# A graph attention layer on one core: SBUF buffers placed at multiples of 512 bytes, and two buffers made one

## The chip, the cores and the metric

The kernel runs on one core of a Trainium2 chip. The metric is the device time of one execution in microseconds (us), lower is better. The kernel before took 824.68 us (median of 3 runs, 822.72 to 824.89).

## What is computed

```python
N = 4096; D = 256; scale = 1 / sqrt(D)
x_bar = mean(x, axis=0)
lQ, lK, lV = masked_x @ Wlq, x @ Wlk, x @ Wlv + blv
gQ, gK, gV = masked_x @ Wgq, x_bar @ Wgk, x_bar @ Wgv + bgv
es, eV     = masked_x @ Wes, masked_x @ Wev + bev
local = where(adj, lQ @ lK.T * scale, -1e9)          # 4096 x 4096
glob  = gQ @ gK.T * scale                            # one per row
m     = max(rowmax(local), glob, es)
le, ge, ee = exp(local - m), exp(glob - m), exp(es - m)
den   = sum(le) + ge + ee
res   = le / den @ lV + ge / den * gV + ee / den * eV
out   = layernorm(x + max(res, masked_x))            # over D, eps 1e-5
```

Everything is float32. `adj` is 4096 x 4096 bytes. The reference is computed in full precision, and the kernel keeps it by splitting each matmul operand into a high and a low part in the format fp32r.

## The kernel before, in words

Each engine has its own program, and the engines meet at semaphores. The preparation (L254 to L790) turns `x` into the keys `kt_hi`, `kt_lo` (for each partition 2 x 4096 columns each) and the values `val` (32 chunks of 256 columns of the high part beside 256 of the low one); these stay in SBUF for the whole run. Then 32 tiles of 128 query rows follow, two in a loop body. A tile's work is cut into 8 slots j, one for each block of 512 keys:

- **TensorE (PE)**: a slot is `scores` (6 matmuls of 512 columns; stationary `mt_hi`, `mt_lo`, moving `kt_hi`, `kt_lo`) and `weigh_values` (12 matmuls of 256 columns; stationary `pt_hi`, `pt_lo`, moving `val`) for an earlier tile. All of them are issued by `three_passes`, so their lines are L433, L434 and L435. At j = 6 come 6 matmuls with `we_hi`, `we_lo`.
- **VectorE (DVE)**: adds the mask to the scores and takes the maximum (`mask_scores`, L823), transposes 32 x 32 squares of the exponentials (`turned`, L853), makes `pt_lo` (L860), and does the row ends: `own_part` (L845, at j = 7), `add_values`, `reconstruct`, `moments`, and `normalise` (L901, at j = 5), which writes the result rows `y`.
- **ScalarE (ACT)**: exponentials (L653) and `pt_hi` (L664).
- **GpSimd (POOL)**: turns the bytes of `adj` into a bias (L373), and does `shared_part` for each tile: `by_gv` = gv times one scalar (L382), `by_bev` = bev times another (L384), and their sum into `by_gv` (L389), for which `own_part` waits; then the inverse deviation (L395, L398).
- **SyncE (SP)**: issues all DMAs in an order written out by hand: the squares go out to DRAM (`spare<-turned`) and come back (`score<-spare`), `adj`, `masked_x` and `x` are loaded, and the store of `y` (L339) is the last in a tile.

In the slot of tile T the DVE runs `normalise` for tile T - 3, and GpSimd runs `shared_part` for tile T - 1. `y` has one buffer: `normalise` waits until the store before has landed (`out_stored`, which is raised by 16 once ahead of all stores).

The buffers of SBUF are laid out in the order in which they are declared, each beginning where the one before ends, rounded up to 32 bytes; the buffers of the preparation share their room with those that are declared after `prep.close()`. The first buffer of the kernel begins at byte 16512 of each partition, 128 past a multiple of 512.

Of the kernel before, what the change touches and what calls it, by code (L numbers as in the profile page):

```python
# [6 lines left out]
F32 = mybir.dt.float32  # L7
F32R = mybir.dt.float32r
U8 = mybir.dt.uint8
# [3 lines left out]
P = 128  # L13
N = 4096
D = 256
C = D // P
TILES = N // P
PAIRS = TILES // 2
KEYS = 512
BLOCKS = N // KEYS  # L20
SUB = KEYS // P
EDGES = (0, 2, 4, 6, 8)
PIECES = len(EDGES) - 1
# [5 lines left out]
MOVES = 16 * QUADS  # L29
SPLIT_LAG = 5  # L30
VALUE_LAG = 6
SCALE = D ** -0.5
MASKED = 1.0e9
LOWEST = -3.0e38
# [7 lines left out]
def back(i, par, n):  # L42

    return i - (n + 1 - par) // 2, (par - n) % 2


def exists(i):

    return not isinstance(i, int) or 0 <= i < PAIRS


def at_least(engine, semaphore, value):

    if not isinstance(value, int) or value > 0:
        engine.wait_ge(semaphore, value)


def piece_keys(piece):
    return slice(EDGES[piece] * KEYS, EDGES[piece + 1] * KEYS)
# [7 lines left out]
def behind(i, par, j, lag):  # L67

    return back(i, par, 1 if j >= lag else 2) + ((j - lag) % BLOCKS,)


def keep_apart(engine):

    engine.nop(nofuse=True)


def gnn_resnorm(nc, x, adj, masked_x, wlq, wlk, wlv, blv, wgq, wgk, wgv, bgv, wes, wev, bev, out):
# [15 lines left out]
    with ExitStack() as ctx:  # L93
        def sb(name, shape, dt, where=ctx):
            return where.enter_context(nc.sbuf_tensor(name, shape, dt))

        def sem(name):
            return ctx.enter_context(nc.semaphore(name))


        kt_hi = sb("kt_hi", [P, C, N], F32R)
        kt_lo = sb("kt_lo", [P, C, N], F32R)
        val = sb("val", [P, N // P, 2 * D], F32R)
        ident = sb("ident", [P, P], F32)
        we_hi = sb("we_hi", [P, C, D + 2], F32R)
        we_lo = sb("we_lo", [P, C, D + 2], F32R)
        bev_all = sb("bev_all", [P, D], F32)
        gv = sb("gv", [P, D], F32)
        small = sb("small", [P, 16], F32)
        neg_max = [small[:, k:k + 1] for k in range(2)]  # L110
        den, rden = small[:, 2:3], small[:, 3:4]
        mean_var = small[:, 4:6]
# [29 lines left out]
        gk = sb("gk", [P, C], F32, prep)  # L142
        prep.close()
        score = [sb(f"score{k}", [P, N], F32) for k in range(2)]
        tops = [sb(f"tops{k}", [P, 2 + BLOCKS], F32) for k in range(2)]
        parts = [sb(f"parts{k}", [P, PIECES + 2], F32) for k in range(2)]
        own = sb("own", [P, D], F32)
        by_gv = sb("by_gv", [P, D], F32)
        by_bev = sb("by_bev", [P, D], F32)
        acc = sb("acc", [P, D], F32)  # L150
        y = sb("y", [P, D], F32)
        pt_hi = [sb(f"pt_hi{k}", [P, KEYS], F32R) for k in range(2)]
        pt_lo = [sb(f"pt_lo{k}", [P, KEYS], F32R) for k in range(2)]
        turned = sb("turned", [P, PIECES, QUADS, RUN], F32)
        fin_in = sb("fin_in", [P, 2, D], F32)

        ps = ctx.enter_context(nc.psum_tensor("ps", [P, 8, KEYS], F32))

# [23 lines left out]
        out_stored = sem("out_stored")  # L182
# [22 lines left out]
        shared_ready = sem("shared_ready")  # L205
# [148 lines left out]
        @block.gpsimd  # L354
        def _(gp):
            gp.memset(ident[:], 0.0).then_inc(consts_ready, 1)
            gp.wait_ge(consts_ready, 1)
            gp.affine_select(out=ident[:], in_=ident[:], compare_op=ALU.not_equal, fill=1.0, base=0,
                             pattern=[[-1, P]], channel_multiplier=1).then_inc(consts_ready, 1)
            gp.memset(minus_half[:], -0.5).then_inc(consts_ready, 1)  # L360


            def bias(i, par, piece):
                t = 2 * i + par
                if piece % HALF == 0:
                    gp.wait_ge(adj_loaded[piece // HALF], 16 * (t + 1))
                cols = piece_keys(piece)
                if not isinstance(i, int) or i > 0:
                    gp.wait_ge(pt_ready, BLOCKS * (t - 2) + EDGES[piece + 1])
                elif piece == 0 and par == 0:  # L370
                    gp.wait_ge(k_split, BLOCKS)
                keep_apart(gp)
                gp.tensor_scalar(score[par][:, cols], adj_in[:, cols], -1.0, MASKED,  # L373
                                 ALU.add, ALU.mult).then_inc(bias_ready, 1)

            def shared_part(i, par):

                t = 2 * i + par
                gp.wait_ge(ge_ready, t + 1)
                at_least(gp, own_ready, t)  # L380
                keep_apart(gp)
                gp.tensor_scalar(by_gv[:], gv[:], parts[par][:, PIECES:PIECES + 1], None,  # L382
                                 ALU.mult).then_inc(gv_scaled, 1)
                gp.tensor_scalar(by_bev[:], bev_all[:], parts[par][:, PIECES + 1:PIECES + 2], None,  # L384
                                 ALU.mult).then_inc(bev_scaled, 1)
                gp.wait_ge(gv_scaled, t + 1)
                gp.wait_ge(bev_scaled, t + 1)
                keep_apart(gp)
                gp.tensor_tensor(by_gv[:], by_gv[:], by_bev[:], ALU.add).then_inc(shared_ready, 1)  # L389

            def inverse_deviation(i, par):
                t = 2 * i + par
                gp.wait_ge(mean_ready, t + 1)
                keep_apart(gp)
                gp.tensor_scalar(var_eps[:], mean_var[:, 1:2], EPS, 1.0, ALU.add,  # L395
                                 ALU.mult).then_inc(var_ready, 1)
                gp.wait_ge(var_ready, t + 1)
                gp.tensor_tensor(rstd[:], var_eps[:], minus_half[:], ALU.pow).then_inc(rstd_ready, 1)  # L398

            def tile(i, par):  # L400
                ni, npar = back(i, par, -1)
                pi, ppar = back(i, par, 1)
                fi, fpar = back(i, par, 3)
                if exists(i):
                    bias(i, par, 1)
                    bias(i, par, 2)
                if exists(pi):
                    shared_part(pi, ppar)
                if exists(i):
                    bias(i, par, 3)  # L410
                if exists(fi):
                    inverse_deviation(fi, fpar)
                if exists(ni):
                    bias(ni, npar, 0)

            bias(0, 0, 0)
            for i in range(2):
                tile(i, 0)
                tile(i, 1)
            with gp.Fori(2, PAIRS - 1) as i:  # L420
                tile(i, 0)
                tile(i, 1)
            for i in (PAIRS - 1, PAIRS):
                tile(i, 0)
                tile(i, 1)
            tile(PAIRS + 1, 0)
# [3 lines left out]
        def _(pe):  # L430
# [115 lines left out]
            def transpose_weights(i, par, g):  # L546
                u = 2 * BLOCKS * i + BLOCKS * par + g
                if g in EDGES:
                    pe.wait_ge(exp_ready, PIECES * (2 * i + par) + EDGES.index(g) + 1)
                if g >= 2:  # L550
                    pe.wait_ge(pt_ready, u - 1)
                for k in range(SUB):
                    last = pe.transpose(ps[:, T_BANK + g % 2, k * P:(k + 1) * P],  # L553
                                        score[par][:, g * KEYS + k * P:g * KEYS + (k + 1) * P],
                                        ident[:])
                last.then_inc(t_ready, 1)
# [25 lines left out]
            def slot(i, par, j):  # L582
# [3 lines left out]
                if exists(ti) and is_last(ti, tpar):  # L586
                    transpose_weights(ti, tpar, g)
                vi, vpar, g = behind(i, par, j, VALUE_LAG)
                if exists(vi):
# [101 lines left out]
        def _(dve):  # L691
# [25 lines left out]
            def step(ins):  # L717

                steps[0] += 1
                ins.then_inc(prep_dve, 1)  # L720
                dve.wait_ge(prep_dve, steps[0])
# [36 lines left out]
            def k_lo(b):  # L758
# [7 lines left out]
            a_psum = ps[:, 7, :].rearrange(two, c=C)  # L766
            step(dve.tensor_scalar(a_hi[:], a_psum, SCALE, None, ALU.mult))
            step(dve.scalar_tensor_tensor(a_lo[:], a_psum, SCALE, a_hi[:].bitcast(F32), ALU.mult,
                                          ALU.subtract))
# [28 lines left out]
            def global_key(j):  # L798
# [6 lines left out]
                if j == 4:  # L805
                    dve.wait_ge(prep_pe, 4)
                    step(dve.tensor_scalar(raw["we"][:, :, D:D + 1], ps[:, 4, C:2 * C].rearrange(
                        "p (c n) -> p c n", n=1), SCALE, None, ALU.mult))
                    step(dve.tensor_copy(we_hi[:], raw["we"][:]))
# [86 lines left out]
            def normalise(i, par):  # L896

                t = 2 * i + par
                dve.wait_ge(rstd_ready, t + 1)
                dve.wait_ge(out_stored, 16 * (t + 1))  # L900
                dve.tensor_scalar(y[:], acc[:], mean_var[:, 0:1], rstd[:], ALU.subtract,  # L901
                                  ALU.mult).then_inc(y_ready, 1)

# [85 lines left out]
```

## Time and profile before

| | |
|---|---|
| median of 3 runs | 824.68 us (822.72 to 824.89) |
| the profiled execution | 824.39 us, its span 822.6 us |
| PE busy | 803.1 us (98%) |
| DVE busy | 657.5 us (80%) |
| ACT busy | 338.8 us (41%) |
| POOL busy | 253.7 us (31%) |
| mean granted TensorE clock | 0.994 of full speed |
| DMA | 170.32 MB in 152965 packets |

The span runs from the first to the last instruction; the profiled execution's time is 1.8 us more than its span. A busy PE means that some matmul is under way; since matmuls overlap, the distance from the start of one to the start of the next tells its pace, and the duration shown does not.

### The profile page before, as it was taken

What the parts mean: (1) busy time and instruction counts of PE and PEld (TensorE: products, weight loads), DVE (VectorE), ACT (ScalarE), POOL (GpSimd) and SP (SyncE); (2) the same over time, 40 slices, a digit from 0 to 9 for tenths busy, and PEclk for the clock granted to TensorE, in tenths of its full rate; (3) what the DMA queues carried; (4) which work ended last, traced back from release to release, by engine and by line L of the source; (5) the groups of instructions that cost most, each with busy time, mean ns of one, the idle gap of its engine ahead of it and who ended that gap; (6) DMA issues with size and microseconds to landing.
All of it is one profiled execution on the core that took longest, in us unless ns stands there. A gap on an engine that the chain in (4) does not pass through costs nothing.

```text
span 822.6 us, 16982 instructions
## 1 busy us (share of the span) xinstructions
PE 803.1 (98%) x5224; PEld 727.7 (88%) x5224; DVE 657.5 (80%) x1373; ACT 338.8 (41%) x593; POOL 253.7 (31%) x295
## 2 busy tenths in 40 slices
PE   6999899999999999999999999999999999999996
PEld 5898799999999999899999999999999999999986
DVE  3777678889888888888888888888898888888864
ACT  1441344444444334444444433444444343444451
POOL 0003143323233333333223333333323333333220
PEclk9999999999999999999999999999999999999999
DMA  7211787677878787787878788786778788887731
GB/s 223 77 51 39 212 259 226 217 219 229 226 216 236 230 252 237 214 240 210 232 208 234 225 248 249 228 234 216 222 217 224 215 236 249 240 235 220 219 84 33
DMA packets 152965, 170.32 MB, mean 207 GB/s; under 512 B 46832, under 2 KB 128880, under 8 KB 152944
## 3 DMA queue, kind: packets, MB, share of 16 engines
q1 hardware_dynamic: 152944, 170.06, 71.3%
q8 instruction: 11, 0.18, 0.1%
q14 instruction: 10, 0.08, 0.0%
HBM read 100.80 MB, written 69.21 MB: 207 GB/s over the span
## 4 chain that ended last, share of the span: by engine, by line
PE 94%; DVE 2%; DMA 2%; SPq 1%; ACT 1%; issue 1%; POOL 0%; POOLq 0%; DVEq 0%; ACTq 0%
PE ps L433 31%; PE ps L435 31%; PE ps L434 31%; DMA x_in<-in_x_dram 1%; PE ps L457 1%; SPq L262 0%; PE ps L553 0%; DMA score<-spare 0%; DMA spare<-turned 0%; DVE kt_lo L761 0%; DVE pt_lo L860 0%; ACT score L653 0%; ACT pt_hi L664 0%; DVE turned L853 0%; SPq L299 0%
## 5 line engine op out<-in xcount | busy, mean ns | idle before, releaser
L373 POOL TENSOR_SCALAR score<-adj_in 128x1024 f32<-128x1024 uint8 x128 | 135.6, 1060 | 517.0 <-DVE pt_lo L860 408.9
L664 ACT ACTIVATE pt_hi<-score 128x512 fp32r<-128x512 f32 x248 | 156.3, 631 | 327.7 <-PE ps L435 319.2
L433 PE MATMUL ps<-val,pt_hi 128*128 128x256 f32 x1024 | 286.3, 280 | 4.1 <-DVE pt_lo L860 4.1
L435 PE MATMUL ps<-val,pt_lo 128*128 128x256 f32 x1024 | 284.7, 278 | 0.0
L434 PE MATMUL ps<-val,pt_hi 128*128 128x256 f32 x1024 | 284.1, 277 | 0.0
L823 DVE CUSTOM_DVE_ANT_0 score<-ps,score 128x512 f32<-128x512 f32 x256 | 173.7, 679 | 89.6 <-PE ps L435 87.3
L433 PEld LDWEIGHTS ps<-val,pt_hi 128*128 128x128 f32 x1024 | 192.5, 188 | 16.4 <-DVE pt_lo L860 5.3
L433 PE MATMUL ps<-kt_hi,mt_hi 128*128 128x512 f32 x512 | 203.0, 396 | 0.0
L435 PE MATMUL ps<-kt_hi,mt_lo 128*128 128x512 f32 x512 | 202.6, 396 | 0.0
L434 PEld LDWEIGHTS ps<-val,pt_hi 128*128 128x128 f32 x1024 | 193.2, 189 | 10.5
L434 PE MATMUL ps<-kt_lo,mt_hi 128*128 128x512 f32 x512 | 201.8, 394 | 0.0
L435 PEld LDWEIGHTS ps<-val,pt_lo 128*128 128x128 f32 x1024 | 192.5, 188 | 0.0
L860 DVE TENSOR_TENSOR pt_lo<-score,pt_hi 128x512 fp32r<-128x512 f32 x248 | 183.9, 742 | 6.6 <-ACT pt_hi L664 6.4
L853 DVE STREAM_TRANSPOSE turned<-score 128x1024 f32<-128x1024 f32 x124 | 153.8, 1241 | 21.4 <-ACT score L653 21.4
L653 ACT ACTIVATE score<-score,small 128x1024 f32<-128x1024 f32 x128 | 145.6, 1138 | 0.0
L435 PEld LDWEIGHTS ps<-kt_hi,mt_lo 128*128 128x128 f32 x512 | 96.3, 188 | 22.8
L434 PEld LDWEIGHTS ps<-kt_lo,mt_hi 128*128 128x128 f32 x512 | 97.0, 189 | 11.8
L433 PEld LDWEIGHTS ps<-kt_hi,mt_hi 128*128 128x128 f32 x512 | 96.4, 188 | 11.9
L650 ACT ACTIVATE parts<-tops,small 128x2 f32<-128x2 f32 x32 | 9.5, 296 | 94.8 <-DVE small L831 94.8
L384 POOL TENSOR_SCALAR by_bev<-bev_all,parts 128x256 f32<-128x256 f32 x32 | 40.1, 1254 | 0.0
L382 POOL TENSOR_SCALAR by_gv<-gv,parts 128x256 f32<-128x256 f32 x32 | 29.9, 934 | 15.2 <-DVE own L845 7.4
L389 POOL TENSOR_TENSOR by_gv<-by_gv,by_bev 128x256 f32<-128x256 f32 x32 | 23.6, 738 | 4.4
(88 smaller groups left out, 587.7 us busy)
## 6 DMA issues: line engine op xcount, KB each, us to landing
spare<-turned SPq DMA_DIRECT2D x124, 512.0 KB, 3.8
score<-spare SPq DMA_DIRECT2D x496, 128.0 KB, 3.9
adj_in<-in_adj_dram SPq DMA_DIRECT2D x64, 256.0 KB, 4.4
x_in<-in_x_dram SPq DMA_DIRECT2D x8, 512.0 KB, 3.8
m_in<-in_L_gnn_masked_x_dram SPq DMA_DIRECT2D x64, 64.0 KB, 3.3
fin_in<-in_L_gnn_masked_x_dram SPq DMA_DIRECT2D x32, 128.0 KB, 3.5
fin_in<-in_x_dram SPq DMA_DIRECT2D x32, 128.0 KB, 4.5
out_dram<-y SPq DMA_DIRECT2D x32, 128.0 KB, 3.4
```

Source lines behind the costliest of these rows:

```text
L373: gp.tensor_scalar(score[par][:, cols], adj_in[:, cols], -1.0, MASKED, ALU.add, ALU.mult).then_inc(bias_ready, 1)
L382: gp.tensor_scalar(by_gv[:], gv[:], parts[par][:, PIECES:PIECES + 1], None, ALU.mult).then_inc(gv_scaled, 1)
L384: gp.tensor_scalar(by_bev[:], bev_all[:], parts[par][:, PIECES + 1:PIECES + 2], None, ALU.mult).then_inc(bev_scaled, 1)
L389: gp.tensor_tensor(by_gv[:], by_gv[:], by_bev[:], ALU.add).then_inc(shared_ready, 1)
L433: pe.matmul(o, w_hi, m_hi, start=start, stop=False, skip_group_check=True)
L434: pe.matmul(o, w_hi, m_lo, start=False, stop=False, skip_group_check=True)
L435: return pe.matmul(o, w_lo, m_hi, start=False, stop=stop, skip_group_check=True)
L653: act.activation(score[par][:, cols], score[par][:, cols], ACT.Exp, bias=neg_max[par][:], accum_out=parts[par][:, piece:piece + 1]).then_i ...
L664: act.activation(by_squares(pt_hi[g % 2][:]), transposed(par, g, is_last(i, par)), ACT.Copy).then_inc(pt_hi_ready, 1)
L823: dve.tensor_tensor_reduce(mine, ps[:, S_BANK + j % S_BANKS, :], mine, 1.0, LOWEST, ALU.add, ALU.max, tops[par][:, 2 + j:3 + j]).then_inc( ...
L853: dve.transpose(turned[:, piece].rearrange("p b (k q) -> p k b q", q=B), score[par][:, piece_keys(piece)].rearrange("p (k b q) -> p k b q" ...
L860: dve.tensor_tensor(by_squares(pt_lo[g % 2][:]), transposed(par, g, is_last(i, par)), by_squares(pt_hi[g % 2][:].bitcast(F32)), ALU.subtra ...
```

## The change

What it does:

- `small`, `tops`, `parts` and 128 unused bytes (`room`) are declared first, so that `kt_hi` and all that follow begin at multiples of 512 bytes. `we_hi` and `we_lo` (2064 bytes each) go to the end, with 480 unused bytes between them.
- `by_bev` is no buffer of its own any more: GpSimd writes its second product into `y`. For that GpSimd waits, ahead of it, until the store of tile t - 3 has landed; and `normalise` of tile t waits until `shared_part` of tile t + 2 is done.

```diff
+FIRST_ROOM, SECOND_ROOM = 128, 480
...
+        small = sb("small", [P, 16], F32)
+        tops = [sb(f"tops{k}", [P, 2 + BLOCKS], F32) for k in range(2)]
+        parts = [sb(f"parts{k}", [P, PIECES + 2], F32) for k in range(2)]
+        sb("room", [P, FIRST_ROOM], U8)
         kt_hi = sb("kt_hi", [P, C, N], F32R)
         kt_lo = sb("kt_lo", [P, C, N], F32R)
         val = sb("val", [P, N // P, 2 * D], F32R)
         ident = sb("ident", [P, P], F32)
-        we_hi = sb("we_hi", [P, C, D + 2], F32R)
-        we_lo = sb("we_lo", [P, C, D + 2], F32R)
...
-        small = sb("small", [P, 16], F32)
...
         score = [sb(f"score{k}", [P, N], F32) for k in range(2)]
-        tops = [sb(f"tops{k}", [P, 2 + BLOCKS], F32) for k in range(2)]
-        parts = [sb(f"parts{k}", [P, PIECES + 2], F32) for k in range(2)]
         own = sb("own", [P, D], F32)
         by_gv = sb("by_gv", [P, D], F32)
-        by_bev = sb("by_bev", [P, D], F32)
         acc = sb("acc", [P, D], F32)
         y = sb("y", [P, D], F32)
+        by_bev = y
...
         fin_in = sb("fin_in", [P, 2, D], F32)
+        we_hi = sb("we_hi", [P, C, D + 2], F32R)
+        sb("more_room", [P, SECOND_ROOM], U8)
+        we_lo = sb("we_lo", [P, C, D + 2], F32R)
...
                                  ALU.mult).then_inc(gv_scaled, 1)
+                at_least(gp, out_stored, 16 * (t - 1))
+                keep_apart(gp)
                 gp.tensor_scalar(by_bev[:], bev_all[:], parts[par][:, PIECES + 1:PIECES + 2], None,
...
                 dve.wait_ge(out_stored, 16 * (t + 1))
+                dve.wait_ge(shared_ready, min(t + 3, TILES) if isinstance(t, int) else t + 3)
                 dve.tensor_scalar(y[:], acc[:], mean_var[:, 0:1], rstd[:], ALU.subtract,
```

Where the buffers begin, in bytes past a multiple of 512, by the sizes and the rule above:

| buffers | role | before | after |
|---|---|---|---|
| kt_hi, kt_lo, val | moving in the tiles | 128 | 0 |
| mt_hi, mt_lo | stationary | 256 | 0 |
| pt_hi, pt_lo | stationary | 448 | 0 |
| we_hi / we_lo | moving at j = 6 | 128 / 160 | 0 / 0 |
| xs_hi, xs_lo | stationary and moving in the preparation | 256 | 0 |
| wv_hi, wv_lo | moving in the preparation | 256 | 0 |
| adj_in, m_in, x_in, score | filled by DMAs | 256 | 0 |
| turned, fin_in, own, by_gv, acc, y | | 448 | 0 |
| ident / bev_all, gv | | 128 / 192 | 0 |

The order of instructions on PE, ACT and SP is the same. On GpSimd the new wait stands on the second product. This is the even tile of the loop body before, and then with the change (`waits` names the semaphores that a row waits for):

```order
L369 REGISTER_ALU [waits adj_loaded1]
L373 TENSOR_SCALAR score<-adj_in 128x1024 [waits pt_ready]
L382 TENSOR_SCALAR by_gv<-gv,parts 128x256 [waits ge_ready,own_ready]
L384 TENSOR_SCALAR by_bev<-bev_all,parts 128x256
L389 TENSOR_TENSOR by_gv<-by_gv,by_bev 128x256 [waits gv_scaled,bev_scaled]
```

```order
L372 REGISTER_ALU [waits adj_loaded1]
L376 TENSOR_SCALAR score<-adj_in 128x1024 [waits pt_ready]
L385 TENSOR_SCALAR by_gv<-gv,parts 128x256 [waits ge_ready,own_ready]
L56 REGISTER_ALU
L389 TENSOR_SCALAR y<-bev_all,parts 128x256 [waits out_stored]
L394 TENSOR_TENSOR by_gv<-by_gv,y 128x256 [waits gv_scaled,bev_scaled]
```

The three instructions of `shared_part` stand in the same order; one register instruction, which works out the value to wait for, and one wait have come between the first and the second. On DVE the row that writes `y` has a third wait. This is the odd tile of the loop body with what stands around that row, before and then with the change:

```order
L704 ISA [waits mt_ready]
L705 CAST mt_hi<-m_in 128x256 [waits s_ready]
L706 REGISTER_ALU
L707 TENSOR_TENSOR mt_lo<-m_in,mt_hi 128x256 [waits mt_hi_ready]
L901 TENSOR_SCALAR y<-acc,small 128x256 [waits out_stored,rstd_ready]
L818 REGISTER_ALU
```

```order
L709 ISA [waits mt_ready]
L710 CAST mt_hi<-m_in 128x256 [waits s_ready]
L711 REGISTER_ALU
L712 TENSOR_TENSOR mt_lo<-m_in,mt_hi 128x256 [waits mt_hi_ready]
L906 REGISTER_ALU [waits out_stored,rstd_ready]
L907 TENSOR_SCALAR y<-acc,small 128x256 [waits shared_ready]
L823 REGISTER_ALU
```

One register instruction has come ahead of the row; in the even tile it is the same.

## Rows read from the trace of the kernel before

**Rows 1.** The page, shares of the span by engine, and the chain by engine.

```profile
PE 803.1 (98%) x5224; PEld 727.7 (88%) x5224; DVE 657.5 (80%) x1373; ACT 338.8 (41%) x593; POOL 253.7 (31%) x295
...
PE 94%; DVE 2%; DMA 2%; SPq 1%; ACT 1%; issue 1%; POOL 0%; POOLq 0%; DVEq 0%; ACTq 0%
```

**Rows 2.** Waits between 102 and 768 us, one of seven: us in total, times, longest.

```profile
DVE score L823 <- PE ps L435: 79.5, 130, 1.6
```

**Rows 3.** Windows: us, then busy by engine (instructions), PEclk, DMA share, GB/s.

```profile
216.85:239.95 23.10, 23.10 (x153) 21.00 (x151) 19.50 (x43) 9.79 (x18) 7.93 (x9) 1.00 0.77 229
239.95:262.80 22.85, 22.85 (x152) 20.71 (x151) 18.99 (x42) 9.70 (x18) 7.90 (x9) 1.00 0.81 229
721.27:744.39 23.12, 23.12 (x153) 21.00 (x152) 19.51 (x43) 9.80 (x18) 7.93 (x9) 1.00 0.78 229
102.27:767.24 664.97, 664.97 (x4352) 603.17 (x4351) 556.40 (x1199) 282.72 (x494) 229.80 (x260) 1.00 0.79 229
```

**Rows 4.** Window at 99 us, the columns of rows 3.

```profile
98.20:99.90 1.70, 1.70 (x8) 1.51 (x8) 0.76 (x2) 0.63 (x1) 0.00 (x0) 0.50 1.11 265
```

**Rows 5.** Timeline of PE at 99 us: start us, shown us, instruction.

```profile
99.00 0.63 PE L433 MATMUL ps<-kt_hi,mt_hi 128*128 128x512 f32 x1
99.43 0.63 PE L434 MATMUL ps<-kt_lo,mt_hi 128*128 128x512 f32 x1
```

**Rows 6.** The same at 406 us: the first matmuls of a slot, and of the next.

```profile
405.78 0.39 PE L433 MATMUL ps<-kt_hi,mt_hi 128*128 128x512 f32 x1
406.01 0.39 PE L434 MATMUL ps<-kt_lo,mt_hi 128*128 128x512 f32 x1
...
407.18 0.28 PE L433 MATMUL ps<-val,pt_hi 128*128 128x256 f32 x1
407.30 0.28 PE L434 MATMUL ps<-val,pt_hi 128*128 128x256 f32 x1
...
408.55 0.39 PE L433 MATMUL ps<-kt_hi,mt_hi 128*128 128x512 f32 x1
```

**Rows 7.** The same at 225 us, a slot of the tile that begins at 216.85 us.

```profile
225.22 0.40 PE L433 MATMUL ps<-kt_hi,mt_hi 128*128 128x512 f32 x1
...
227.08 0.28 PE L434 MATMUL ps<-val,pt_hi 128*128 128x256 f32 x1
227.20 0.28 PE L435 MATMUL ps<-val,pt_lo 128*128 128x256 f32 x1
...
228.03 0.40 PE L433 MATMUL ps<-kt_hi,mt_hi 128*128 128x512 f32 x1
```

**Rows 8.** The same in the preparation: values, then keys.

```profile
46.03 0.28 PE L434 MATMUL ps<-wv_lo,xs_hi 128*128 128x256 f32 x1
46.15 0.28 PE L435 MATMUL ps<-wv_hi,xs_lo 128*128 128x256 f32 x1
...
48.02 0.39 PE L433 MATMUL ps<-xs_hi,a_hi 128*128 128x512 f32 x1
48.25 0.39 PE L434 MATMUL ps<-xs_lo,a_hi 128*128 128x512 f32 x1
```

**Rows 9.** Timeline of POOL at 409 us.

```profile
411.10 1.25 POOL L384 TENSOR_SCALAR by_bev<-bev_all,parts 128x256 f32<-128x256 f32 x1
412.49 0.74 POOL L389 TENSOR_TENSOR by_gv<-by_gv,by_bev 128x256 f32<-128x256 f32 x1
```

**Rows 10.** Timeline of DVE at 418 us.

```profile
417.92 0.41 DVE L901 TENSOR_SCALAR y<-acc,small 128x256 f32<-128x256 f32 x1
418.64 0.69 DVE L823 CUSTOM_DVE_ANT_0 score<-ps,score 128x512 f32<-128x512 f32 x1 [0.31 <-PE ps L435]
```

**Rows 11.** Timeline of SP's queue at 399 us, and landings in the view of tile y.

```profile
399.21 0.47 SPq L339 DMA_DIRECT2D out_dram<-y  x1
...
DMA to landing us min/median/max: 1.7/3.4/5.7
```

**Rows 12.** Timeline of DVE at the end.

```profile
820.04 0.41 DVE L901 TENSOR_SCALAR y<-acc,small 128x256 f32<-128x256 f32 x1 [1.02 <-POOL small L398]
```

## The prediction

> **What bounds the kernel now.** I read the busy times first, then the chain of waits, the waits of the steady part, windows of single tiles, and last the timeline of PE, matmul by matmul. PE is busy for 98% of the span and 94% of the chain that ends last runs through it [rows 1]. In the steady part nothing holds PE up: between 102 and 768 us the view of waits has seven entries, none of them PE's, while DVE waited for PE 130 times, 79.5 us in all [rows 2]. So a tile costs what its matmuls cost. Tile 8 takes 22.85 us at a granted clock of 1.00, and the 29 tiles from tile 2 on take 664.97 us [rows 3]. The time after the change is therefore decided by one thing, the pace of PE's matmuls; all else must first get past idle time of another engine.
>
> That pace has a part that is not explained by the columns. At 99 us the granted clock is 0.50, the level of 1.2 GHz [rows 4], and matmuls of 512 columns start 0.43 us apart [rows 5]: one column per cycle (512 / 1.2 GHz = 0.427) and nothing more. At the level of 2.4 GHz one column per cycle would be 0.213 us for 512 columns and 0.107 for 256, a slot 6 x 0.213 + 12 x 0.107 = 2.56 us. The slot at 405.78 us takes 2.77: its six large matmuls 1.40 us (0.233 each) and its twelve small ones 1.37 us (0.114 each) [rows 6]. The excess, 0.21 us in each of 256 slots, is 54 us of the run. It shows only at the full clock, so something beside the array, as the reading of an operand, gives slightly less than the array could take. And it moves without any change of address: in tile 7 a slot takes 2.81 us, with small matmuls 0.12 apart [rows 7], and whole tiles take 23.10 or 23.12 us, though tile 8 between them takes 22.85 [rows 3].
>
> **The change part by part.**
>
> *The second product goes into y.* GpSimd's instruction (1.25 us) reads and writes as many bytes as before. It gets one register instruction and one wait, for a store whose issue began at 399.21 us and which lands after 5.7 us at the most, so by 404.9 [rows 11]; the product begins at 411.10 [rows 9], 6.2 us later. The wait is always met, and the register work, some 0.1 us, shifts the sum from 412.49 to about 412.6. Queued behind it is a bias that may not start before a `pt_lo` of DVE, which comes later still.
>
> *The third wait of normalise.* It asks for the sum that ends at 412.49 + 0.74 = 413.23 us [rows 9], and `normalise` begins at 417.92 [rows 10]: 4.7 us of cover, met again. The register instruction costs DVE up to 0.1 us a tile; behind it stands the masking of the next scores, for which DVE then sat idle 0.31 us until PE had made them [rows 10]. This idle time hides it; without it, it would cost 32 x 0.1 = 3.2 us only if PE were in turn waiting for DVE, and it is not [rows 2]. At the very end there is no cover: the last `normalise` (820.04 us) is on the chain [rows 12]. There its wait is for a value long reached: I take 0.1 us, between nothing and 0.2.
>
> *Small buffers first, unused bytes.* They issue nothing. Nothing in the trace separates DVE, ACT or DMA by the start of a buffer, so from the trace I bound this by what those engines could give: they are off the path in the steady part, and lie on the chain with 2% (DVE), 2% (DMA) and 1% (ACT) [rows 1]. A tenth of 5% of 823 us is 4 us either way as an outer bound; I take 0.
>
> *The placement of PE's operands.* The moving `kt` and `val` go from 128 past a multiple of 512 to 0, the stationary ones from 256 and 448 to 0. This is the unknown. Its nearest rows are those of the preparation, where both operands stood at 256: keys 0.23 us apart, values 0.12 [rows 8]. The large matmuls have the same pace at 256 as at 128 (0.233), which says that the start does not matter; the small ones are 0.006 slower than 0.114, but `val` itself shows 0.12 at unmoved addresses in tile 7 [rows 7]. I take no change. What remains is how many tiles fall into the slow form. Had all 29 the pace of tile 8, they would take 29 x 22.85 = 662.65, so that form costs 2.3 us now, nine tiles at 0.25. None left gives -2.3 us; all 29 slow give 29 x 0.25 - 2.3 = +4.9.
>
> Sum against the profiled execution, 824.39 us (its span 822.6 and 1.8 around it): 0 + 0.1 + 0 + 0 = 824.5 us. The median of the runs shown is 824.68, 0.3 above that execution, so the two agree; I give 824.5. For this likeliest case alone the range is 822.0 to 829.0.
>
> The Trainium skill has a rule that bears on the largest unknown. In "SBUF — State Buffer", section "SBUF: two separate sides", it says that TensorE has ports of its own on SBUF and never waits for another engine there. By that rule placing buffers apart from those of other engines can give nothing, and PE's excess is between its own two reads or within one; the trace agrees so far as tile 7 and tile 8 do the same work beside them and only PE's pace differs.
>
> **The rivals.**
>
> *A, faster: the start past a boundary costs PE a little in each matmul.* 256 columns are 1024 bytes of a partition. From 128 past a multiple of 512 they cross two boundaries, from 0 only one; 512 columns cross four, and then three. If the excess is a price per boundary, it is (0.114 - 0.107) / 2 = 3.5 ns by the small matmuls and (0.233 - 0.213) / 4 = 5 ns by the large ones. Each slot then gains 12 x 3.5 + 6 x 5 = 72 ns, 256 slots 18.4 us, and the preparation (192 small, 96 large) about 1.6: 824.5 - 20 = 804.5 us. For it: the excess is about twice as large for twice the bytes or more. Against it: a price per byte gives that too, and starts at 128 and 256, which cross equally often, are the only ones that the trace has, so it can't decide. Should the boundary also spoil the reads that follow, the whole excess of 54 us would go: 770.5 us.
>
> The Trainium skill, "TensorE: Matmul & The Clock Gate", section "Back-to-back issue gap", gives N / 2.4 + 2.5 ns for matmuls back to back. By it a slot would be 6 x 215.8 + 12 x 109.2 = 2605 ns, an estimate, and 256 slots 42 us less than now, 782 us; the trace is above that rule everywhere at the full clock, and this form of A is where the rule would end.
>
> *B, slower: equal starts make PE's two reads collide.* PE reads the stationary operand of the next matmul while it streams the moving one. In the preparation both start at 256, and the small matmuls are 0.12 apart throughout [rows 8], against 0.114 where they start at 448 and 128 [rows 6]. The change gives all operands the same start. Then 3072 small matmuls cost 0.006 us more, less what is slow already (2.3 us): +16 us, 840.5 us. It decides against the kernel from 0.8 ns a matmul. Against it: `val` shows 0.12 also at unequal starts [rows 7], and large ones at equal starts are not slower.
>
> *C, slower: a late store.* If stores landed over 6.2 us later than now, GpSimd would hold the product back, `normalise` would wait on it, and behind `normalise` all masking of scores and so PE. Each us beyond 6.2 + 4.7 + 0.31 costs 32 us in the run, about 856. The longest landing is 5.7 us [rows 11]; next to nothing speaks for it.
>
> *D: placement means nothing to any engine* is the forecast itself.
>
> **How the numbers follow.** A measurement of this kernel can tell 0.3% from no change, 2.5 us. Forecast (no change of pace): 0.50; of it 0.43 within 0.3%, 0.03 faster and 0.04 slower by the tiles in the slow form. A: 0.30, with 0.04 in it for the whole excess or most of it. B, in full or in part: 0.16. C: 0.02. The remaining 0.02 lies near no change. So faster 0.33, same 0.45, slower 0.22. The range has to take in A, since 0.30 can't be left out: it goes from 803 to 829, and leaves out most of B, C and the far form of A, under 0.2.
>
> **What would show it.** Right: six large and twelve small matmuls of a steady slot again in 2.77 us, a tile in 22.85 us or 0.25 more, PE without a wait between 102 and 768 us; `y` by GpSimd beginning about 11 us into the tile with no wait for the store, and `normalise` none for `shared_ready`. A shows as small matmuls at 0.110 and large ones at 0.228; B as small ones at 0.12 in all tiles; C as a wait of GpSimd for `out_dram`. A slot of another length with none of PE's waits would make the forecast wrong at the term that I set to 0.

## The result

The changed kernel took 835.51 us (median of 6 runs, 834.46 to 837.65) against 824.78 us (6 runs) for the kernel before: 1.0133 times as long, 95% interval 1.0115 to 1.0152. It is 10.7 us slower, where no change was forecast.

The page of the changed kernel looks as before: the span is 834.9 us, and PE has grown with it from 803.1 to 815.5 us busy [rows 1], while DVE's busy time went from 657.5 to 658.5 only.

```profile
PE 815.5 (98%) x5224; PEld 742.3 (89%) x5224; DVE 658.5 (79%) x1373; ACT 339.6 (41%) x593; POOL 255.0 (31%) x295
...
PE 94%; DVE 2%; DMA 2%; SPq 1%; ACT 1%; issue 0%; POOL 0%; POOLq 0%; DVEq 0%; ACTq 0%
```

So PE is still what bounds it, and it is PE that has become slower. Windows of tiles 7 and 8 and of tiles 2 to 30 together, with the columns of [rows 3]:

```profile
220.25:243.53 23.28, 23.28 (x152) 21.21 (x151) 19.69 (x43) 9.85 (x18) 7.95 (x9) 1.00 0.75 220
243.53:266.81 23.28, 23.28 (x152) 21.22 (x151) 18.94 (x42) 9.69 (x18) 7.95 (x9) 1.00 0.81 226
103.85:778.97 675.12, 675.12 (x4352) 615.21 (x4351) 557.42 (x1199) 283.49 (x494) 231.00 (x260) 1.00 0.77 225
```

Every tile now takes 23.28 us, odd or even. The 29 tiles took 664.97 us before and take 675.12: 0.35 us more per tile, 11.2 us for 32 tiles. PE has no wait here either; the view of waits between 102 and 780 us again has seven entries, with DVE waiting more for PE than before (79.5 us in [rows 2]):

```profile
DVE score L828 <- PE ps L440: 88.4, 131, 1.9
```

The timeline of PE tells which matmuls: the first slot of tile 15, to be read against [rows 6].

```profile
406.49 0.40 PE L438 MATMUL ps<-kt_hi,mt_hi 128*128 128x512 f32 x1
406.72 0.40 PE L439 MATMUL ps<-kt_lo,mt_hi 128*128 128x512 f32 x1
...
407.88 0.28 PE L438 MATMUL ps<-val,pt_hi 128*128 128x256 f32 x1
407.99 0.28 PE L439 MATMUL ps<-val,pt_hi 128*128 128x256 f32 x1
...
409.31 0.40 PE L438 MATMUL ps<-kt_hi,mt_hi 128*128 128x512 f32 x1
```

The six large matmuls take 1.39 us (1.40 before), the twelve small ones 1.43 (1.37 before), 0.12 us apart. That is the whole loss. Averaged over the 216 slots of tiles 2 to 28, by the starts in the timeline, the twelve small ones went from 1.380 us (the slow tiles of before are in that mean) to 1.431, and the six large ones from 1.396 to 1.388. Over 256 slots that is 13 us more and 2 us less.

The two new waits cost nothing in these rows. GpSimd's two products and their sum, in the timeline of POOL, then `normalise` and the masking behind it in that of DVE, and the landing of the stores in the view of the tile `y`:

```profile
416.52 0.93 POOL L385 TENSOR_SCALAR by_gv<-gv,parts 128x256 f32<-128x256 f32 x1
417.43 1.31 POOL L389 TENSOR_SCALAR y<-bev_all,parts 128x256 f32<-128x256 f32 x1
418.88 0.74 POOL L394 TENSOR_TENSOR by_gv<-by_gv,y 128x256 f32<-128x256 f32 x1
```

```profile
424.37 0.41 DVE L907 TENSOR_SCALAR y<-acc,small 128x256 f32<-128x256 f32 x1
425.19 0.69 DVE L828 CUSTOM_DVE_ANT_0 score<-ps,score 128x512 f32<-128x512 f32 x1 [0.42 <-PE ps L440]
```

```profile
DMA to landing us min/median/max: 1.7/3.4/6.4
```

The second product starts right behind the first one, with no idle time noted. The sum ends at 419.62 us, 4.75 us ahead of `normalise` (4.7 before), and DVE still sits idle behind `normalise` until PE has the scores, 0.42 us (0.31 in [rows 10]).

### The profile page after: what moved, and what is told of

It is laid out like the page before. It is cut to its first block, busy times and chain, and to the rows that moved or that the text cites. A ratio compares the mean times of both kernels' runs of the same rounds, so it can differ in the third digit from the quotient of the medians.

```text
span 834.9 us, 17051 instructions
## 1 busy us (share of the span) xinstructions
PE 815.5 (98%) x5224; PEld 742.3 (89%) x5224; DVE 658.5 (79%) x1373; ACT 339.6 (41%) x593; POOL 255.0 (31%) x295
## 4 chain that ended last, share of the span: by engine, by line
PE 94%; DVE 2%; DMA 2%; SPq 1%; ACT 1%; issue 0%; POOL 0%; POOLq 0%; DVEq 0%; ACTq 0%
PE ps L438 31%; PE ps L439 31%; PE ps L440 31%; DMA x_in<-in_x_dram 1%; PE ps L462 1%; DMA score<-spare 0%; PE ps L558 0%; SPq L265 0%; DMA spare<-turned 0%; DVE kt_lo L766 0%; DVE pt_lo L865 0%; ACT score L658 0%; ACT pt_hi L669 0%; SPq L302 0%; DVE turned L858 0%
## 5 line engine op out<-in xcount | busy, mean ns | idle before, releaser
L438 PE MATMUL ps<-val,pt_hi 128*128 128x256 f32 x1024 | 290.1, 283 | 4.5 <-DVE pt_lo L865 4.5
L440 PE MATMUL ps<-val,pt_lo 128*128 128x256 f32 x1024 | 290.2, 283 | 0.0
L439 PE MATMUL ps<-val,pt_hi 128*128 128x256 f32 x1024 | 289.8, 283 | 0.0
L438 PEld LDWEIGHTS ps<-val,pt_hi 128*128 128x128 f32 x1024 | 195.8, 191 | 16.2 <-DVE pt_lo L865 5.7
L439 PEld LDWEIGHTS ps<-val,pt_hi 128*128 128x128 f32 x1024 | 195.8, 191 | 9.7
L440 PE MATMUL ps<-kt_hi,mt_lo 128*128 128x512 f32 x512 | 200.0, 391 | 0.0
L440 PEld LDWEIGHTS ps<-val,pt_lo 128*128 128x128 f32 x1024 | 195.8, 191 | 0.0
L389 POOL TENSOR_SCALAR y<-bev_all,parts 128x256 f32<-128x256 f32 x32 | 41.5, 1296 | 0.0
L394 POOL TENSOR_TENSOR by_gv<-by_gv,y 128x256 f32<-128x256 f32 x32 | 23.6, 739 | 4.4
```

The costliest lines, as they stand in the source:

```text
L438: pe.matmul(o, w_hi, m_hi, start=start, stop=False, skip_group_check=True)
L439: pe.matmul(o, w_hi, m_lo, start=False, stop=False, skip_group_check=True)
L440: return pe.matmul(o, w_lo, m_hi, start=False, stop=stop, skip_group_check=True)
```

## The experiments

PE's two operands are named by how far they start from each other: "pt - val" and "mt - kt" are the start of the stationary buffer less that of the moving one, the remainder to 512. The kernel before has 320 and 128, the changed one 0 and 0. `kt` and `val` have the same remainder in every run, and a buffer that is moved changes its distance to all the others at once, to `we_hi` and `we_lo` too; the two names stand for the pairs that meet most often. All runs are timed against the kernel before on the same chip. In the kernels made from the changed one, all but `after_all128` leave out the 480 unused bytes between `we_hi` and `we_lo` to make room, so that `we_lo` starts at 32, unless its place is given.

### The waits and the shared buffer alone

From the kernel before, with the two new waits of the change and this:

```diff
-        by_bev = sb("by_bev", [P, D], F32)
+        sb("gap", [P, D], F32)
         acc = sb("acc", [P, D], F32)
         y = sb("y", [P, D], F32)
+        by_bev = y
```

> The layout of before, byte for byte (1024 unused bytes stand where by_bev was), with the second product in y and the two new waits. Theory R (the pace of the small matmuls hangs on how far apart the stationary pt and the moving val start, by their distance past multiples of some size): as before, 824 to 826 us, small matmuls 0.114 apart. Rival W (the waits or the shared buffer shift DVE and GpSimd and with them PE's pace): about 835 us, small matmuls 0.120.

Measured: 822.97 us, ratio 0.9999 (0.9987 to 1.0012). Windows of tiles 16 and 17:

```profile
422.52:445.38 22.86, 22.86 (x153) 20.73 (x152) 18.91 (x42) 9.70 (x18) 7.90 (x9) 1.00 0.82 229
445.38:468.25 22.87, 22.87 (x152) 20.72 (x151) 19.57 (x43) 9.78 (x18) 7.90 (x9) 1.00 0.77 230
```

The shared buffer and its waits are worth nothing that can be told from 0.1% either way, and theory W is out. All of the loss is the layout's.

### All buffers 128 bytes on

```diff
-FIRST_ROOM, SECOND_ROOM = 128, 480
+FIRST_ROOM, SECOND_ROOM = 256, 480
```

> The changed kernel with all buffers moved on by 128 bytes: val and pt both start 128 past a multiple of 512, distance 0. Theory R: 835 us, small matmuls 0.120, since only the distance counts. Rival A (the start of val at 128, as before, is what makes it fast): 824 to 826 us. Rival P (what counts is where pt starts): either.

Measured: 836.05 us, 1.0154 (1.0136 to 1.0173). Tiles 16 and 17:

```profile
428.62:451.90 23.28, 23.28 (x153) 21.21 (x152) 18.93 (x42) 9.69 (x18) 7.94 (x9) 1.00 0.84 227
451.90:475.18 23.28, 23.28 (x153) 21.22 (x152) 19.67 (x43) 9.86 (x18) 7.93 (x9) 1.00 0.78 223
```

Each tile takes what it takes in the changed kernel. `val` starts here where it starts in the kernel before, and it doesn't help. Theory A (the start of the moving operand) is out.

### The pt buffers alone, both ways

From the changed kernel, pt moved to 320, as below; and from `share_only`, with `gap` left out and 192 bytes ahead and 832 behind instead, pt moved to 128, onto the start of `val`:

```diff
+        sb("ahead", [P, 320], U8)
         pt_hi = [sb(f"pt_hi{k}", [P, KEYS], F32R) for k in range(2)]
         pt_lo = [sb(f"pt_lo{k}", [P, KEYS], F32R) for k in range(2)]
+        sb("behind", [P, 192], U8)
```

> The changed kernel, with the four pt buffers alone moved from 0 to 320 past a multiple of 512; val stays at 0, so the distance of the two is 320, as it was before the change (448 - 128). Theory R: small matmuls 0.114 apart again, 824 to 826 us. Rival A (what counts is where the moving operand starts, 0 against 128): 0.120 stays, 835 us. Rival W: 835 us.

> The layout of before with the shared buffer, and the four pt buffers alone moved from 448 to 128 past a multiple of 512, where val starts too: distance 0. acc and y move by a multiple of 512. Theory R: slow, 834 to 837 us, small matmuls 0.120. Rivals A and W's opposite (start of val alone, or nothing but the waits): as share_only.

Measured: `after_pt320` 828.92 us, 1.0060 (1.0041 to 1.0079); `share_pt128` 835.19 us, 1.0136 (1.0116 to 1.0156). Tiles 16 and 17 of the first, tile 16 of the second:

```profile
427.72:450.80 23.08, 23.08 (x152) 21.03 (x151) 18.93 (x42) 9.70 (x18) 7.92 (x9) 1.00 0.81 232
450.80:473.83 23.03, 23.03 (x152) 20.97 (x151) 19.57 (x43) 9.82 (x18) 7.91 (x9) 1.00 0.77 223
```

```profile
428.37:451.65 23.28, 23.28 (x153) 21.22 (x152) 18.94 (x42) 9.71 (x18) 7.94 (x9) 1.00 0.82 231
```

With the layout of before and no operand of PE moved but pt, the full loss is there: 23.28 us a tile. So the place of pt against the others makes it. That it is the distance to val is argued: pt and val are what the small matmuls read, and it is these that are slower. But the way back is only half as long: with pt apart again a tile takes 23.08 or 23.03 us, not 22.85. Theory R as I had put it was incomplete. (`we_lo` also went from 0 to 32 in `after_pt320`; that alone brings nothing back, as `after_pt256` below has it at 32 too and takes 835.67 us.)

### mt as well

mt gets unused bytes ahead of it too, 128 in the first kernel and 320 in the others; `score`, `xs`, `a`, `wv`, `own` to `y` move along with it.

```diff
+        sb("ahead_mt", [P, 128], U8)
         mt_hi = [sb(f"mt_hi{k}", [P, C, P], F32R) for k in range(2)]
```

> After the run with pt alone at 320, half of the loss was back and half not (small matmuls 0.118 apart). Here kt and val stay at 0, mt goes to 128 and pt to 320: both distances, mt - kt = 128 and pt - val = 320, are those of before, while no absolute start is. Theory R2 (the distances of all pairs that PE reads in turn count, mt's too): small matmuls 0.114, 822 to 825 us. Rival R1 (only pt - val counts, and the rest of the loss comes from val's start at 0): 828 to 830 us, 0.118.

> The same with mt at 320 too, so all four stationary buffers of the tiles stand 320 from what they meet. R2 with a price for each pair: large matmuls as before or better, small ones 0.114, 819 to 825 us. R1: 828 to 830 us.

> The fourth corner: mt at 320, pt at 0, kt and val at 0. With both at 0 the time was 835.5 us, with pt alone moved 829, with both moved 822. If the two prices add, mt alone gives 835.5 - 7 = 828.5 us. If mt's distance only decides in which form the small matmuls run once pt is apart from val, it gives nothing here: 834 to 836 us, small matmuls 0.120.

Measured: `mt128_pt320` 823.22 us, 0.9999 (0.9989 to 1.0008); `mt320_pt320` 822.06 us, 0.9987 (0.9973 to 1.0001); `mt320_pt0` 835.93 us, 1.0155 (1.0133 to 1.0177). Tiles 16 and 17 of the first two, tile 16 of the third:

```profile
423.85:446.70 22.85, 22.85 (x152) 20.71 (x151) 18.89 (x42) 9.69 (x18) 7.89 (x9) 1.00 0.84 226
446.70:469.58 22.88, 22.88 (x152) 20.73 (x151) 19.59 (x43) 9.79 (x18) 7.88 (x9) 1.00 0.83 232
```

```profile
423.47:446.27 22.80, 22.80 (x152) 20.66 (x151) 18.89 (x42) 9.70 (x18) 7.89 (x9) 1.00 0.84 228
446.27:469.14 22.87, 22.87 (x153) 20.70 (x151) 19.61 (x43) 9.79 (x18) 7.89 (x9) 1.00 0.80 231
```

```profile
429.45:452.74 23.29, 23.29 (x153) 21.08 (x151) 18.94 (x42) 9.71 (x18) 7.96 (x9) 1.00 0.85 229
```

The first has the distances of before and no start of before: kt and val at 0, score at 128, turned at 0. It has the tiles of before, 22.85 and 22.88 us. All of PE's operands in the tiles stand 128 bytes lower in it than in the kernel before, `we_hi` and `we_lo` too, so here, as in `after_all128`, a common move changes nothing: distances count, and the starts of the other buffers count for nothing that can be measured. Which distance of mt counts, that to kt or that to we, these runs don't separate, as mt moved against both.

The third kernel shows that the two prices don't add: with pt and val both at 0, moving mt gives nothing in the sum, and the 828.5 us for additive prices missed by 7. It does change both kinds of matmul. A slot of its tile 16, from the timeline of PE:

```profile
433.67 0.28 PE L439 MATMUL ps<-val,pt_hi 128*128 128x256 f32 x1
...
435.09 0.40 PE L439 MATMUL ps<-kt_hi,mt_hi 128*128 128x512 f32 x1
...
436.49 0.28 PE L439 MATMUL ps<-val,pt_hi 128*128 128x256 f32 x1
```

The small ones take 1.42 us and the large ones 1.40. By the mean over 216 slots the small ones gained 0.014 us on the changed kernel (1.417 against 1.431) and the large ones lost 0.016 (1.404 against 1.388). So the 0.120 a small matmul that was expected here was 0.118, though pt and val start alike.

### How far apart

pt alone at other places in the changed kernel (mt - kt is 0), and pt at 448 with mt at 320:

> The changed kernel with pt alone at 64. If the distance counts by its remainder to 128 or to 256 (320 leaves 64 for both), this equals pt at 320: 828 to 830 us, 0.118. If the whole distance to 512 counts, anything up to 836 us.

> The changed kernel with pt alone at 256. If the remainder to 128 or 256 counts, this equals distance 0: 835 us, 0.120. If the remainder to 512 counts, it is as fast as or faster than at 320: 829 us or less.

> The changed kernel with pt alone at 128. Distances 64 and 320 gave the same, and so did 0 and 256, so the distance counts by its remainder to 128 or to 256. If to 128, this equals distance 0: 835 us, small matmuls 0.120. If to 256, it is a new point: between 822 and 835 us; that mt at 128 from kt was as good as at 320, and better than at 0, speaks for 256.

> The changed kernel with pt alone at 32. If two reads collide within stretches of 64 bytes, 32 is as bad as 0, 835 us; if the price falls off with the distance, it lies between 829 and 835 us.

> mt at 320, pt at 448, kt and val at 0. 448 leaves 64 to 128 and 192 to 256. If a remainder of 64 to 128 is what a fast small matmul needs: 821 to 830 us, small matmuls in one of the two forms (0.114, 0.118), never 0.120. If the remainder to 256 counts: anything.

| run | pt - val | mt - kt | us | ratio to before |
|---|---|---|---|---|
| changed kernel | 0 | 0 | 835.51 | 1.0133 |
| after_pt32 | 32 | 0 | 832.65 | 1.0109 (1.0087 to 1.0131) |
| after_pt64 | 64 | 0 | 828.53 | 1.0057 (1.0039 to 1.0075) |
| after_pt128 | 128 | 0 | 837.01 | 1.0176 (1.0153 to 1.0199) |
| after_pt256 | 256 | 0 | 835.67 | 1.0151 (1.0133 to 1.0170) |
| after_pt320 | 320 | 0 | 828.92 | 1.0060 (1.0041 to 1.0079) |
| mt320_pt448 | 448 | 320 | 834.63 | 1.0145 (1.0124 to 1.0167) |
| mt320_pt320 | 320 | 320 | 822.06 | 0.9987 (0.9973 to 1.0001) |

Tiles 16 and 17 with pt at 64, and tile 16 with pt at 128:

```profile
426.63:449.71 23.08, 23.08 (x152) 21.03 (x151) 18.93 (x42) 9.70 (x18) 7.92 (x9) 1.00 0.83 229
449.71:472.74 23.03, 23.03 (x153) 20.97 (x151) 19.57 (x43) 9.82 (x18) 7.91 (x9) 1.00 0.75 226
```

```profile
429.23:452.57 23.34, 23.34 (x152) 21.27 (x151) 18.92 (x42) 9.69 (x18) 7.94 (x9) 1.00 0.80 230
```

The tiles with pt at 64 are those with pt at 320, to 0.01 us, and the times with 0 and 256 agree too. 128 is the worst, 23.34. So 64 and 320 go together and 0 and 256; 448, which leaves 64 to 128 as they do but 192 to 256, does not. The remainder of the distance to 256 orders all of them, and of the five tried (0, 32, 64, 128, 192) only 64 is good; 192 was tried in one kernel, beside mt at 320. 32 lies between 0 and 64. For pt at 128 I had leaned to a period of 256 and 822 to 835 us. The 837.01 us fell outside that and alone would have spoken for a period of 128; it is 448 that speaks against that one, and there the 821 to 830 us, which a period of 128 would give, did not come.

### The other pairs

In the kernels so far `xs` and `wv` of the preparation start equally, and the `we` matmuls have distances that nobody chose.

From `mt320_pt320`, the first line puts a and wv 64 past xs, the second we_lo at 128:

```diff
+        sb("ahead_a", [P, 64], U8, prep)
         wk_t = sb("wk_t", [P, C, D], F32, prep)
...
+        sb("ahead_we", [P, 96], U8)
         we_lo = sb("we_lo", [P, C, D + 2], F32R)
```

> mt and pt at 320 with kt and val at 0, and besides the pairs of the preparation and of the we matmuls set apart too: xs at 320 against wv at 384 and a at 384, we_lo at 128 instead of 32. If their small matmuls (192 and 192) fall from 0.120 to 0.114, that is 2.3 us less than with mt and pt alone, which was 822.1: 819 to 821 us, 0.4% under the kernel before. If the pace there has another cause, 822 us.

> mt and pt at 320, and of the last run's two moves only that of the preparation (wv and a at 384 against xs at 320); we_lo back at 32. If we_lo's place brought the slow form: 820 to 822 us, the small matmuls of the preparation at 0.113 to 0.118, twelve small ones in the tiles in 1.365. If the preparation's place brought it: 827 to 829 us.

> mt and pt at 320, and of the last run's two moves only we_lo at 128. If we_lo's place brought the slow form: 827 to 830 us. If not: 822 us.

Measured: both moves 828.64 us, 1.0070 (1.0051 to 1.0089), a clear miss; that of the preparation alone 821.47 us, 0.9986 (0.9977 to 0.9996); that of `we_lo` alone 826.78 us, 1.0053 (1.0034 to 1.0071). Tiles 16 and 17 with `we_lo` moved, then PE's small matmuls in the third slot of tile 17 there (first one, and the large one behind the twelve):

```profile
426.09:448.94 22.85, 22.85 (x153) 20.73 (x151) 18.93 (x42) 9.74 (x18) 7.88 (x9) 1.00 0.83 227
448.94:472.08 23.14, 23.14 (x152) 21.05 (x151) 19.62 (x43) 9.81 (x18) 7.93 (x9) 1.00 0.81 229
```

```profile
455.95 0.28 PE L440 MATMUL ps<-val,pt_hi 128*128 128x256 f32 x1
...
457.36 0.39 PE L440 MATMUL ps<-kt_hi,mt_hi 128*128 128x512 f32 x1
```

The twelve take 1.41 us in this slot, in others of the same run 1.365, at the same addresses. Counted over the 216 slots of tiles 2 to 28 by the starts in the timeline, 91 slots are in the fast form with `we_lo` at 128 and 198 with it at 32 (`mt320_pt320`). So the place of `we_lo`, which two matmuls of a tile's 150 read, changes how many slots run in which form, for whole tiles. The two forms are those of [rows 6] and [rows 7]: the kernel before has 168 of 216 in the fast one.

The same count explains the half that was missing above: `after_pt320` and `after_pt64` have only 32 of 216 slots in the fast form. What moving mt gave there, 7 us, is the form, from 32 slots to 198 at about 0.048 us each, less what the large matmuls lose. But mt moved against `we_hi` and `we_lo` as well as against kt, and the place of `we_lo` alone is worth nearly 5 us, so no run says how much of the 7 is due to kt. The share is not fixed by the starts either: `share_only`, with every start of before, has 197 of 216 in its one trace, against 168.

The kernel with the preparation's pairs apart, tiles 16 and 17, and two of its values matmuls, six apart, in the timeline of PE:

```profile
422.60:445.40 22.80, 22.80 (x152) 20.66 (x151) 18.88 (x42) 9.70 (x18) 7.89 (x9) 1.00 0.84 230
445.40:468.26 22.86, 22.86 (x153) 20.69 (x151) 19.59 (x43) 9.80 (x18) 7.88 (x9) 1.00 0.82 229
```

```profile
39.34 0.28 PE L440 MATMUL ps<-wv_hi,xs_hi 128*128 128x256 f32 x1
...
40.02 0.28 PE L440 MATMUL ps<-wv_hi,xs_hi 128*128 128x256 f32 x1
```

The six take 0.68 us, 0.113 each, against 0.120 in [rows 8]; in other blocks they are at 0.118, and the keys' large matmuls went from 0.228 to 0.233 by the same move. So it is worth some tenths of a us where 2.3 were hoped for. This version has the lowest median: 0.14% under the kernel before, which its interval just separates from nothing, and not to be told from `mt320_pt320`.

## Why the prediction was wrong

The forecast was no change at 824.5 us in a range from 803 to 829; measured were 835.5. The range took in rival A (0.30) and left out rival B (0.16), which is what came.

- **What bounds the kernel** was right: PE's pace alone, no wait of PE, and it decided the result.
- **The second product** and **the third wait**, costed at 0 and 0.1 us: borne out to within 1 us, which is what the interval of `share_only` (0.9987 to 1.0012) allows; 0.1 us can't be told from 0. **Small buffers and unused bytes**, costed at 0: `mt128_pt320` has nearly all other buffers elsewhere than before and gives 0.9999.
- **The placement of PE's operands: "I take no change"** is the step that failed; it is worth +10.7 us. I dismissed the nearest rows on two grounds, and both came from rounding to two digits. The first was that the large matmuls of the preparation, at equal starts, had the pace of those in the tiles, 0.233. They had not. [rows 8] show two neighbours; these two, from the same timeline, are nine apart:

```profile
47.10 0.39 PE L435 MATMUL ps<-xs_hi,a_lo 128*128 128x512 f32 x1
...
49.15 0.39 PE L435 MATMUL ps<-xs_hi,a_lo 128*128 128x512 f32 x1
```

That is 2.05 us for nine, 0.228 each. So the trace of before held both signs: at equal starts the large ones are faster and the small ones slower than in the tiles. The second was that `val` showed 0.12 at unmoved addresses in tile 7. Read to three digits that is 0.118, another form, which costs 1.41 us for twelve, while those of the preparation cost 0.120. Two paces that round to the same number were taken for one.
- **Rival A** is out in both of its forms. `share_only` (val at 128) and `mt128_pt320` (val at 0) have the same distances and take 822.97 and 823.22 us, so the boundaries crossed cost nothing that can be seen. Its sum had a slip as well: 192 x 3.5 ns + 96 x 5 ns for the preparation are 1.15 us, not 1.6. The Trainium skill ("TensorE: Matmul & The Clock Gate", "Back-to-back issue gap") gives N / 2.4 + 2.5 ns as the gap of an isolated matmul at the full clock, by which twelve small ones would take 1.31 us, an estimate. No run reached it: the best form has 1.365.
- **Rival B** is what happened, at the chance of 0.16. It forecast small matmuls 0.12 apart in all tiles, and they are. Its condition, equal starts, is enough for the loss: `share_pt128` gives pt the start of val and leaves PE's other operands where they were. That the two reads collide is its reading of this, and no row shows it. Its size was off, 16 us against 10.7. The 0.006 us are 0.0052 by the slots (1.431 against 1.369 in the fast form, for twelve), so 3072 of them are 16 us and not 18.4; the old slow form takes 3 of them off where 2.3 were counted, and the large matmuls, which B left out, give 2 back. And B was too narrow: distances of 128 and 256 are as bad as 0.
- **The objection to B**, that large matmuls at equal starts are not slower, was true and pointed further than I saw. In tile 1, while no small matmuls are between them, the large ones start like this (the first and the last of 22 in the timeline of PE), with the change and then before:

```profile
82.61 0.39 PE L438 MATMUL ps<-kt_hi,mt_hi 128*128 128x512 f32 x1
...
87.37 0.39 PE L438 MATMUL ps<-kt_hi,mt_hi 128*128 128x512 f32 x1
```

```profile
82.97 0.39 PE L433 MATMUL ps<-kt_hi,mt_hi 128*128 128x512 f32 x1
...
87.86 0.40 PE L433 MATMUL ps<-kt_hi,mt_hi 128*128 128x512 f32 x1
```

21 intervals take 4.76 us with the change, 0.227 each, and 4.89 us before, 0.233 each, where mt - kt is 128. The keys of the preparation say the same. Equal starts make the large ones faster and the small ones slower.
- The Trainium skill's statement that TensorE never waits for another engine at SBUF ("SBUF — State Buffer", "SBUF: two separate sides") agrees with all runs: every difference came from moving one of PE's operands against another, and moving the buffers of the other engines did nothing that can be measured. In the prediction this spoke only against other engines; it gave no reason to put the distances between PE's own operands at nothing.

What stays open is how the two reads meet inside the chip: why 64 is good and 192 is not, why moving mt gave 7 us with pt at 320 and nothing with pt at 0, whether it did so by its distance to kt or to we, and what puts a slot into one of its two forms. That the reads of the stationary and the moving operand collide is argued from the pace and from what moving each does to it; no row shows the reads themselves.

## What to carry to other kernels

When PE is busy all the time and its matmuls are short (here 256 columns of 4 bytes with a new stationary operand each), look at the spacing of their starts to three digits, and try the distance between the stationary and the moving buffer before anything else: here 64 by the remainder to 256 was good, and the round numbers (0, 128, 256) cost 1.3 to 1.8% of the run. Aligning every buffer to the same power of two makes all distances 0, which cost 1.3% here, and is no safe default. When a trace has one place that does what the change will do everywhere, its price is the forecast until something explains it away to the last digit.

## What the runs showed of the hardware

- The pace of back-to-back matmuls at the full granted clock depends on where PE's operands start against each other: twelve with 256 columns of fp32r take 1.365 or 1.37 us at the best places, 1.43 with all starts alike, and 1.45 with pt - val at 128 (most slots of `after_pt128`). Large ones with 512 columns go the other way, 0.227 us at equal starts and 0.233 at a distance of 128.
- At the same addresses there are two forms of a slot, 1.365 and 1.41 us, and a run can hold one for many slots. The place of `we_lo`, read by two matmuls in a tile, moved the share of the fast form from 198 to 91 of 216 slots and the time from 0.9987 to 1.0053 of the kernel before.
- At the granted clock of 0.50 no such excess shows, for large matmuls in [rows 4, 5] and for small ones in the changed kernel, with pt and val both at 0. Its window with the columns of [rows 3], and two of its small matmuls, ten apart:

```profile
97.50:99.90 2.40, 2.40 (x13) 2.40 (x12) 0.66 (x3) 0.54 (x1) 0.00 (x0) 0.50 0.94 296
```

```profile
96.72 0.41 PE L439 MATMUL ps<-val,pt_hi 128*128 128x256 f32 x1
...
98.85 0.41 PE L440 MATMUL ps<-val,pt_lo 128*128 128x256 f32 x1
```

Ten take 2.13 us, 0.213 each, which is one column per cycle at the level of 1.2 GHz (256 / 1.2 GHz = 0.213). The price of equal starts shows only at the level of 2.4 GHz.
